# Position fields in two VectorE operations, the node shift and the window flags in one selection matmul, and side work spread over the units

**Profiler page.** How to read it: one execution, slowest core, us unless ns; L and a number is a source line. 1 busy time by engine, 2 the same in 40 slices (tenths; PEclk the granted TensorE clock), 3 DMA queues, 4 the chain that set the end, 5 groups by cost and what they waited for, 6 DMA issues and landing times.

```text
span 1224.3 us, 16326 instructions; the slowest of 8 cores (1218.3 to 1224.3 us)
## 1 busy us (share of the span) xinstructions
PE 1148.6 (94%) x5110; PEld 624.9 (51%) x5110; DVE 847.4 (69%) x1417; ACT 728.1 (59%) x1016; POOL 355.8 (29%) x303
## 2 busy tenths in 40 slices
PE   3697999999999999998999999999999999999997
PEld 1563545555544555444555544445556655455463
DVE  6655778854888954878985487878994668766352
ACT  2266646766666767654666766576755776666231
POOL 1000325532232332232543223234332323334200
PEclk9798989999999999998999998999999999999998
DMA  5505444532544442544553244476552356544021
GB/s 127 144 6 162 137 129 116 161 96 79 147 130 138 136 108 81 149 122 112 138 145 112 78 143 110 135 188 171 124 158 83 109 137 180 139 134 134 18 54 28
DMA packets 71260, 146.87 MB, mean 120 GB/s; under 512 B 17492, under 2 KB 36200, under 8 KB 71048
## 3 DMA queue, kind: packets, MB, share of 16 engines
q1 hardware_dynamic: 71176, 145.83, 44.0%
HBM read 129.70 MB, written 16.09 MB: 119 GB/s over the span
## 4 chain that ended last, share of the span: by engine, by line
PE 83%; DVE 9%; issue 3%; ACT 2%; DMA 2%; SPq 0%; DVEq 0%; POOLq 0%; ACTq 0%
PE ring L944 30%; PE ring L947 28%; PE ps_acc L916 4%; PE ring L784 4%; PE ring L901 2%; PE ring L818 2%; PE ring L929 2%; DVE early L1564 2%; PE ring L744 1%; PE ring L723 1%; DVE fields L1314 1%; PE ring L850 1%; DMA spread<-rows_d 1%; PE ring L756 1%; PE ring L773 1%
## 5 line engine op out<-in xcount | busy, mean ns | idle before, releaser
L535 POOL TENSOR_TENSOR early<-early 128x392 f32<-128x392 f32 (+3 forms) x288 | 350.5, 1217 | 796.2 <-DVE early L1564 780.0
L944 PE MATMUL ring<-early,tab 128*128 128x392 f32 (+3 forms) x1152 | 501.7, 518 | 12.1 <-DVE early L1551 12.1
L947 PE MATMUL ring<-early,tab 128*128 128x392 f32 (+3 forms) x1152 | 485.7, 504 | 0.0
L1564 DVE SCALAR_TENSOR_TENSOR early<-early,ring 128x392 f32<-128x392 f32 (+3 forms) x576 | 314.5, 565 | 234.4 <-PE ring L947 219.4
L947 PEld LDWEIGHTS ring<-early,tab 128*128 128x128 f32 x1152 | 221.9, 193 | 171.2 <-issue 41.8
L944 PEld LDWEIGHTS ring<-early,tab 128*128 128x128 f32 x1152 | 208.1, 192 | 181.0 <-issue 88.4
L1177 ACT ACTIVATE early<-spread,y_bias 128x784 f32<-128x784 f32 (+1 forms) x288 | 264.2, 965 | 33.9 <-POOL early L535 28.8
L1169 ACT ACTIVATE early<-spread,y_bias 128x784 f32<-128x784 f32 (+1 forms) x144 | 139.9, 972 | 84.2 <-PE ring L947 68.7
L1170 ACT ACTIVATE early<-early,ones 128x784 f32<-128x784 f32 (+1 forms) x144 | 140.4, 975 | 4.7
L1551 DVE TENSOR_SCALAR early<-early 128x784 f32<-128x784 f32 (+1 forms) x144 | 137.3, 953 | 5.0
L1549 DVE TENSOR_SCALAR early<-spread,y_bias 128x784 f32<-128x784 f32 (+1 forms) x144 | 97.2, 675 | 5.0 <-DVE tab L1492 1.7
(11 more groups left out here) (169 smaller groups left out, 773.8 us busy)
## 6 DMA issues: line engine op xcount, KB each, us to landing
spread<-rows_d SPq DMA_DIRECT2D x192, 392.0 KB, 4.4
spread<-rows_d SPq DMA_DIRECT2D x64, 448.0 KB, 4.9
spread<-rows_d SPq DMA_DIRECT2D x48, 196.0 KB, 4.1
rows_d<-fields SPq DMA_DIRECT2D x96, 55.1 KB
spread<-rows_d SPq DMA_DIRECT2D x16, 224.0 KB, 3.6
rows_d<-fields SPq DMA_DIRECT2D x32, 63.0 KB
point_d<-u SPq DMA_DIRECT2D x4, 406.0 KB, 3.5
u<-point_d SPq DMA_DIRECT2D x4, 406.0 KB
```

Of the source, the lines that this page charges most:

```text
L535: nc.gpsimd.tensor_tensor(live(s, sums[:, s // QUAD % 2, s % QUAD, :]), live(s, weight_y[:, s // 2 % 2, 0, s % 2, :]), live(s, weight_y[:, ...
L944: nc.tensor.matmul(live(s, bank), tab[:, scene, 0, j * 128:(j + 1) * 128], live(s, clamp_x[:, s // 2 % 2, 0, s % 2, :]), start=True, stop= ...
L947: nc.tensor.matmul(live(s, bank), tab[:, scene, 1, j * 128:(j + 1) * 128], live(s, clamp_x[:, s // 2 % 2, 1, s % 2, :]), start=False, stop ...
L1564: v.scalar_tensor_tensor(rows, rows, 1.0, live(s, bank), ALU.min, ALU.mult)\
```

**Old kernel.**

- median of 3 runs: 1226.44 us (1225.96 to 1238.36)
- profiled execution, own time: 1226.03 us
- its span, slowest core: 1224.3 us (cores 1218.3 to 1224.3)
- mean granted TensorE clock of the cores: 0.971 to 0.975 of full speed
- busy: TensorE, VectorE, ScalarE, GpSimd: 1148.6, 847.4, 728.1, 355.8 us
- chain that ended last, by engine: PE 83%, DVE 9%

**Computes.**

```python
def deform_conv(x, wp, bp, wc):
    b, c, h, w = x.shape                       # (.., 32, 56, 29): 9 taps
    offset = conv2d(x, wp, 1) + bp[None, :, None, None]
    xpad = jnp.pad(x, ((0, 0), (0, 0), (1, 1), (1, 1)))
    ...
    p = p0[None] + p_n[None, :, None, None] + offset
    p = jnp.transpose(p, (0, 2, 3, 1))
    qf = jax.lax.stop_gradient(jnp.floor(p))
    qltx = jnp.clip(qf[..., :N], 0, Hp - 1)
    qrbx = jnp.clip(qf[..., :N] + 1, 0, Hp - 1)
    ...
    px = jnp.clip(p[..., :N], 0, Hp - 1)
    g_lt = (1 + (qltx - px)) * (1 + (qlty - py))
    ...
    xo = g_lt[:, None] * gather(qltx, qlty) + ...   # four neighbours
    return conv2d(xo, wc, 1, stride=KS)

amp3, amp1 = deform_conv(amp, wp_a, bp_a, wc_a), conv2d(amp, w1_a, 0) + b1_a
pha3, pha1 = deform_conv(pha, wp_p, bp_p, wc_p), conv2d(pha, w1_p, 0) + b1_p
```

**Modification.** Four things are done.

- The offset convolution's output has 28 field rows in the place of 18: 9 for x, 9 for y, the 9 for y once more (for the window flags) and a constant row. The 1x1 convolution's 32 channels follow from channel 32 on; with padding it is 64 channels before and after.
- The fields take two VectorE operations in one piece: a comparison with the mirror (a scaled Relu of ScalarE) that writes all flags in bf16, and the minimum. Before, there were four operations in two pieces: side flag, minimum, window flag, and a shift by seven nodes.
- The shift by seven nodes stands in the selection matrix of the flags, and one bf16 flag matmul is left of two.
- The order of side work: before, one piece went with each unit for as long as pieces were ready, and the second pair's "back" came last in the same list. Now the 176 pieces of scenes, offsets, amplitude and phase are spread over the units up to 200, and the 76 pieces of pre 0, back 0 and pre 1 over the units 201 to 284; back 1 follows the units.

```diff
--- before.py
+++ after.py
...
-PT = OFF + C
-PTP = 64
+WINDOWS = OFF
+ONE = WINDOWS + TAPS
+POINTS = 32
+PTP = POINTS + C
...
-    side = [job for job in WOVEN for _ in range(STEPS[job[0]] - opened.get(job, 0))]
+    pieces = [[job for job in jobs for _ in range(STEPS[job[0]] - opened.get(job, 0))] for jobs in WOVEN]
+    totals = [len(jobs) for jobs in pieces]
...
-    def piece():
+    def piece(side):
...
-        moved = piece() or moved
+        for side, total, (first, last) in zip(pieces, totals, SPANS):
+            due = total * min(max(units - first, 0), last - first) / (last - first)
+            if side is pieces[1] and pieces[0]:
+                continue
+            if total - len(side) < due or side is pieces[0] and not moved:
+                moved = piece(side) or moved
         assert moved
-    for job in dict.fromkeys(side):
+    for job in dict.fromkeys(pieces[0] + pieces[1] + [("back", 1)]):
...
-WOVEN = [("scene", 0, 0, 0), ("off", 0, 0), ("scene", 0, 0, 1), ("pha", 0), ("off", 0, 1), ("scene", 0, 1, 0), ("scene", 0, 1, 1), ("amp", 1),
-         ("off", 1, 0), ("scene", 1, 0, 0), ("scene", 1, 0, 1), ("pha", 1), ("off", 1, 1), ("scene", 1, 1, 0),
-         ("scene", 1, 1, 1),
-         ("pre", 0), ("back", 0), ("pre", 1), ("back", 1)]
...
+WOVEN = [[("scene", 0, 0, 0), ("off", 0, 0), ("scene", 0, 0, 1), ("pha", 0), ("off", 0, 1), ("scene", 0, 1, 0), ("scene", 0, 1, 1), ("amp", 1),
+         ("off", 1, 0), ("scene", 1, 0, 0), ("scene", 1, 0, 1), ("pha", 1), ("off", 1, 1), ("scene", 1, 1, 0),
+         ("scene", 1, 1, 1)],
+         [("pre", 0), ("back", 0), ("pre", 1)]]
+SPANS = [(-8, 200), (201, len(UNITS) - 4)]
...
-        flag_sel_p = sb("flag_sel_p", [128, 128])
-        flag_sel = flag_sel_p[:, :].bitcast(BF16).rearrange("p (f m) -> p f m", f=2)
+        flag_sel_p = sb("flag_sel_p", [128, 64])
+        flag_sel = flag_sel_p[:, :].bitcast(BF16)
...
-        flags_s = rest[:, 0:2 * NMAX].bitcast(BF16).rearrange("p (m f n) -> p m f n", m=2, f=2)
-        mirror = rest[:, 2 * NMAX:4 * NMAX].rearrange("p (m n) -> p m n", m=2)
-        rows_s = rest[:, 4 * NMAX:].rearrange("p (m n) -> p m n", m=2)
+        flags_s = rest[:, 0:NMAX].bitcast(BF16).rearrange("p (m n) -> p m n", m=2)
+        mirror = rest[:, NMAX:3 * NMAX].rearrange("p (m n) -> p m n", m=2)
+        rows_s = rest[:, 3 * NMAX:].rearrange("p (m n) -> p m n", m=2)
...
                             nc.tensor.matmul(bank[:, 0:size], row_sel[row, :],
                                              place_a[row, b * IPX + lo:b * IPX + lo + size], start=True, stop=False)
-                            nc.tensor.matmul(bank[:, 0:size], flag_sel[row, 0, :], flags_s[row, i % 2, 0, 0:size],
-                                             start=False, stop=False)
-                            nc.tensor.matmul(bank[:, 0:size], flag_sel[row, 1, :], flags_s[row, i % 2, 1, 0:size],
+                            nc.tensor.matmul(bank[:, 0:size], flag_sel[row, :], flags_s[row, i % 2, 0:size],
...
-                                part = slice(c2 * PTP, c2 * PTP + OFF)
+                                part = slice(c2 * PTP, c2 * PTP + POINTS)
                                 w0 = O_COLS[i] + 4 * c2
                                 k = min(w0 + 4, O_COLS[i + 1]) - w0
-                                to = place_a[row:row + OFF, :].rearrange("p (b w h) -> p w b h", b=PB, w=KW)
+                                to = place_a[row:row + POINTS, :].rearrange("p (b w h) -> p w b h", b=PB, w=KW)
...
-                                             ACT.Relu, bias=limit[rows, 0:1], scale=-1.0).then_inc(mirror_ready, 1)
+                                             ACT.Relu, bias=limit[rows, 0:1], scale=limit[rows, 2:3]).then_inc(mirror_ready, 1)
...
-            def side_flag(m, place, flags, rows):
-
-                v.tensor_scalar(flags[:, 0], place, limit[rows, 1:2], 0.5, ALU.is_ge, ALU.subtract)
+            def fold_field(m, place, flags, rows):
+
+                other = mirror[rows, m % 2, 0:columns(m)[1]]
                 dve.wait_ge(mirror_ready, m + 1)
-                link(v.tensor_tensor(place, place, mirror[rows, m % 2, 0:columns(m)[1]], ALU.min))
-
-            def window_flag(place, flags, rows):
-
-                link(v.tensor_scalar(flags[:, 1], place, limit[rows, 2:3], None, ALU.is_ge))
-                v.scalar_tensor_tensor(place, flags[:, 1], -7.0, place, ALU.mult, ALU.add).then_inc(field_ready, 1)
+                v.scalar_tensor_tensor(flags, place, limit[rows, 1:2], other, ALU.subtract, ALU.is_ge)
+                v.tensor_tensor(place, place, other, ALU.min).then_inc(field_ready, 1)
...
-                        if part < PARTS:
+                        if not odd and part < PARTS:
                             m = PARTS * i + part
                             lo, size = columns(m)
-                            place = place_a[rows, b * IPX + lo:b * IPX + lo + size]
-                            flags = flags_s[rows, m % 2, :, 0:size]
                             dve.wait_ge(place_ready, (th * NB + br) * OFILLS + part + 1)
-                            if odd:
-                                window_flag(place, flags, rows)
-                            else:
-                                side_flag(m, place, flags, rows)
+                            fold_field(m, place_a[rows, b * IPX + lo:b * IPX + lo + size],
+                                       flags_s[rows, m % 2, 0:size], rows)
...
-    row_sel, flag_sel = np.zeros((4, 32, 128)), np.zeros((4, 32, 2, 128))
+    row_sel, flag_sel = np.zeros((4, 32, 128)), np.zeros((4, 32, 128))
...
-                flag_sel[:, n, 0, to] = sides[side % 2]
-                flag_sel[:, TAPS + n, 0, to] = sides[side // 2]
-                flag_sel[:, TAPS + n, 1, to] = 32.0 if second else -32.0
-                flag_sel[:, OFF, 0, to] = -128.0 if second else -64.0
+                flag_sel[:, n, to] = sides[side % 2]
+                flag_sel[:, TAPS + n, to] = sides[side // 2]
+                flag_sel[:, WINDOWS + n, to] = 32.0 if second else -32.0
+                flag_sel[:, ONE, to] = (-64.0 if second else -32.0) - (sides[side % 2] + sides[side // 2]) / 2
         row_sel[:, TAPS + n, ROWS_Q + n] = 1.0
+        flag_sel[:, WINDOWS + n, ROWS_Q + n] = -7.0
...
+    steep = 2.0 ** 24
     limit = np.zeros((4, 32, 3))
-    limit[:, 0:TAPS], limit[:, TAPS:OFF] = (TX, TX / 2, 2.0 ** 20), (TY, TY / 2, 8.0)
-    limit[:, OFF:] = 0.0, 0.0, 2.0 ** 20
+    limit[:, 0:TAPS], limit[:, TAPS:OFF] = (TX, 0.0, -1.0), (TY, 0.0, -1.0)
+    limit[:, WINDOWS:ONE] = -(TY - 8) * steep, 8.0, steep
...
-    pos_wh[2, TAPS:OFF] = b3 - sj
-    pos_ww[0:2, TAPS:OFF] = np.ones(TAPS), FAR * sj
+    for first in (TAPS, WINDOWS):
+        pos_wh[2, first:first + TAPS] = b3 - sj
+        pos_ww[0:2, first:first + TAPS] = np.ones(TAPS), FAR * sj
...
-        w_off[2, :, br, 2, OFF:PT] = w1[:, :, 0, 0].T
+        w_off[:, :, br, :, WINDOWS:ONE] = w_off[:, :, br, :, TAPS:OFF]
+        w_off[2, :, br, 2, POINTS:PTP] = w1[:, :, 0, 0].T
         b_off[:, 0:OFF, br] = f["L1_conv_bp_" + s].reshape(2, TAPS)[:, TAP_ORDER].reshape(OFF)
-        b_off[:, OFF:PT, br] = f["L1_conv_b1_" + s]
+        b_off[:, WINDOWS:ONE, br] = b_off[:, TAPS:OFF, br]
+        b_off[:, POINTS:PTP, br] = f["L1_conv_b1_" + s]
...
```

More of the change, by code:

```diff
@@ L291, in build @@
         gn_rows = sb("gn_rows", [128, 2 * C])
-        fields = sb("fields", [128, 2 * ROW + PB * IPX + 6 * NMAX])
+        fields = sb("fields", [128, 2 * ROW + PB * IPX + 5 * NMAX])
         polar = fields[0:PH, 0:2 * ROW]
@@ L1083, in stage @@
                                 lo, hi = O_COLS[i] + 4 * c2, min(O_COLS[i] + 4 * c2 + 4, O_COLS[i + 1])
-                                ins = cp(s_pt[br][:, lo:hi, :], ps[:, c2, 0:hi - lo, OFF:PT])
+                                ins = cp(s_pt[br][:, lo:hi, :], ps[:, c2, 0:hi - lo, POINTS:PTP])
                             if i == OFILLS - 1:
@@ L1627, in constants @@
                 row_sel[:, n, to] = 1.0
-                flag_sel[:, n, 0, to] = sides[side % 2]
-                flag_sel[:, TAPS + n, 0, to] = sides[side // 2]
-                flag_sel[:, TAPS + n, 1, to] = 32.0 if second else -32.0
-                flag_sel[:, OFF, 0, to] = -128.0 if second else -64.0
+                flag_sel[:, n, to] = sides[side % 2]
+                flag_sel[:, TAPS + n, to] = sides[side // 2]
+                flag_sel[:, WINDOWS + n, to] = 32.0 if second else -32.0
+                flag_sel[:, ONE, to] = (-64.0 if second else -32.0) - (sides[side % 2] + sides[side // 2]) / 2
         row_sel[:, TAPS + n, ROWS_Q + n] = 1.0
+        flag_sel[:, WINDOWS + n, ROWS_Q + n] = -7.0
     out["row_sel"] = row_sel.reshape(128, 128)
-    out["flag_sel"] = halves_packed(flag_sel.reshape(128, 256))
+    out["flag_sel"] = halves_packed(flag_sel.reshape(128, 128))
     node = (np.arange(128) // C)[:, None] + 4 * np.arange(2)[None, :]
```

**After the run.** The edit saved 3.4% of the run time.

The changed kernel took 1187.83 us in the median of four runs (1186.34 to 1190.73). The ratio to the kernel before is 0.966, with a 95% interval from 0.9602 to 0.9719. Against the 1226.44 us of before that is 38.6 us less. The ratio of these two medians is 0.9685; the interval is wide because one of the three runs of before took 1238.36 us. In some executions the cores of one die show a lower clock and the time is some per cent longer; the medians and differences given from here on leave those out. The traces agree with the times: the span of the slowest core went from 1224.3 to 1186.5 us, by 37.8 us.

The account below looks back on a forecast made before the run. The prediction took TensorE to bound the kernel where the change acts. Waits, flag matmul and clock summed to 1226.4 - 17 - 5.5 - 2 = 1202 us, range 1187 to 1220.

Parts of the forecast that it names:

- TensorE bounds the kernel: Where the change acts, TensorE sets the pace: 2.9 us a unit with nothing woven in, 3.7 us among the scenes' pieces.
- The waits, 15 to 18 us back: TensorE's 19.6 us in nine waits for a field's last VectorE operation: 15 to 18 us back, some reappearing behind other VectorE work.
- One flag matmul less, 5 to 6 us: One of the two flag matmuls goes; they start 0.2 us apart, so 32 of them are worth 5 to 6 us.
- The clock, 2 us: Granted clock was 0.95 from 500 to 600 us; fewer waits may keep it up, estimated at 2 us.
- The spreading is near neutral: Spreading side work moves pieces into the last 36 units and out of earlier ones; TensorE's total stays the same.
- What stands behind the units: The 94 us behind the units do not change.
- The way to a slower time: Waits only move to table work or ring banks, last 36 units slow to 3.6 us: about 1240 us; slower, chance 0.06.

**Why the prediction was right in its direction and too small in its size.**

The forecast was 1202 us, in a range from 1187 to 1220, and the time was 1187.83 us, at the very edge. The gain was 38.6 us where 24.5 us were forecast. That it stayed inside the range is partly luck: with the new fields and the old order of side work, so without a price of the spreading that the forecast did not have, the kernel took 1183.06 us, which is below the range.

**The main cause: fields that are ready one piece earlier.** Before, the last two VectorE operations on a position field stood in the piece after the first two, behind six operations on the scene's table and the weighting of a unit, and TensorE waited for them: 19.6 us in nine waits, and its clock fell after several of them. With nothing changed but the place, all four operations in the earlier piece and no work taken away, the kernel took 1190.07 us against 1224.20 us on the same chip. That is 34.1 us, and no wait for a field was left. With the new two operations kept in the later piece, and the old order of side work, it took 1207.46 us and waited 13.0 us for fields; with both in the earlier piece, 1183.06 us. So the place is worth 24 to 34 us, by what else is there. The lighter work (two VectorE operations and a flag matmul fewer) is worth 1190.07 - 1183.06 = 7.0 us where the field is early, and 1224.20 - 1207.46 = 16.7 us where it is late. A part of what the place brings is that the field's last operation also gets shorter there, 558 ns for 1264: 0.7 us in each of nine waits, an estimate of at most 6 of the 19.6 us. No run parts this from the field's being early. The forecast had 551 ns for it as well, and after the change it took 550.

**TensorE bounds the kernel: right.** Four more flag matmuls for each field, 128 in all, whose results are overwritten, added 17.3 us, about 4 us either way, to the kernel with the new fields and the old order.

**The waits, 15 to 18 us back, some of them reappearing behind other VectorE work: right.** The waits for fields went from 19.6 us to none, and all TensorE's waits from 130 to 1130 us from 23.6 to 8.0 us, which is 15.6 us. TensorE's whole idle time fell by 19.8 us, from 75.7 to 55.9. The one long new wait, of 4.9 us near 850 us, is described below.

**One flag matmul less, 5 to 6 us: if anything a little too high.** The measured cost of such a matmul is 0.135 us, so 32 are worth 4.3 us, give or take 1 us. Their spacing in the trace was 0.16 to 0.19 us between neighbours.

**The clock, 2 us: this is the step that failed.** It was right that fewer waits keep the clock up, but the term was mis-sized. It was guessed from the one stretch of 500 to 600 us, whose clock of 0.95 alone stands for 5 us, and the other drops were not summed. Before, the drops between 130 and 1130 us cost 13.6 us, after the change 3.4 us. That is 10.2 us won among the units. Over the whole span it is (1 - 0.971) x 1224.3 = 35.5 us against (1 - 0.981) x 1186.5 = 22.5 us, so 13.0 us won. The other 3 us lie in the inverse FFT behind the units, where no wait for a field stands:

```profile
1151.00:1224.30 73.30, 63.41 (x779) 36.50 (x778) 25.88 (x60) 16.82 (x32) 1.00 (x1) 0.88 0.17 41
1116.00:1186.50 70.50, 60.96 (x778) 35.16 (x778) 25.71 (x60) 16.84 (x32) 1.00 (x1) 0.93 0.18 43
```

The first row is the kernel before, the second the kernel after (start:end, length, busy PE, PEld, DVE, ACT, POOL with instructions, clock, DMA share, GB/s). What the clock costs there goes from 3.8 to 8.8 us over the cores of before and from 0.0 to 9.7 us over those of after, so these 3 us may only be which core was slowest, and are not shown to come from the change. With 21 dummy matmuls put into seven of the waits of the kernel before, and no field ready earlier by it, the kernel took 1213.63 us, 12.3 us less than the 1225.91 us beside it. So in this kernel a wait of TensorE costs its own length and, through the clock, on average more than half as much again: 13.6 us for 19.6 us of waits. The Trainium skill, in "TensorE: Matmul & The Clock Gate", section "Part 1: The HAM clock gate", says that a monitor halves TensorE's clock when the engine has been idle and restores it when it has been busy. The traces and the filled waits agree, though not every wait was followed by a drop: the one of 2.9 us near 775 us left the clock of the slowest core at 1.00.

The sum then closes: 19.8 us of idle time, 13.0 us of clock and 4.3 us of flag matmuls are 37.1 us, beside 37.8 us between the two spans. The clock is given in thousandths, which leaves about 1 us open. These are two single executions, each read on its own slowest core.

**The spreading is near neutral: not settled, and it has a price that the forecast did not name.** With the old fields it brings 4.7 us (ratio 0.9955, 0.9941 to 0.997). With the new fields it may cost some: the kernel took 1187.83 us with it and 1183.06 us without it, on kernels before of 1226.44 and 1224.20 us, and the ratios, 0.966 and 0.9662, leave several us open either way. The last 36 units took 3.2 us each (144 records of the unit's second matmul in the 116 us up to 1116 us) in place of 3.0 (149 records in the 111 us up to 1151 us). What stands behind the units hardly changed, as forecast, but it is 73 us in the kernel before and not 94: the units end at 1151 us.

The price shows in the traces. Near 834 us the load of the sampled amplitude (u<-samp_d) took 15.4 us to land, VectorE stood 7.6 us for it, and TensorE then waited 4.9 us for the clamps that VectorE does next. The chain of waits of the kernel after there (start, duration):

```profile
833.85 15.37 DMA u<-samp_d
...
850.71 0.64 DVE early L1550
...
851.38 0.58 DVE early L1552
...
852.09 1.65 PE ring L953 x2
```

L953's pair of fp32 matmuls for a unit takes 1.65 us here, at half the clock; the clock's mean from 850 to 860 us is 0.66. With the new fields and the old order, no wait for the clamps was longer than 1.6 us among the units, and the clock was 1.00 in all windows up to 1110 us. The spreading does this by itself: with the old fields and only the new order, VectorE stood 8.2 us for that load on the slowest core in place of 3.2 us, and TensorE waited 5.5 us for the clamps. It does not come on every core. In the changed kernel VectorE stood 5.9 to 9.0 us for the load on cores 0, 1, 3, 4 and 7, TensorE waited 3.1 to 6.3 us for the clamps, and the units ended between 1112.7 and 1116.0 us. On cores 2, 5 and 6 it was 1.4 to 2.6 us, 1.1 us, and an end between 1105.3 and 1107.3 us. In the kernel before and with the new fields in the old order, VectorE stood 2.1 to 4.2 us for it on every core. So it is the slowest cores that pay for the late load. Why it lands so late in the new order was not tried.

**The way to a slower time** was that the waits would only move to the table's VectorE work or to the ring of banks, while the last 36 units slow down to 3.6 us. It did not come about: TensorE's waits from 130 to 1130 us fell to 8.0 us in the changed kernel, to 7.7 us with the old order of side work, and to 9.3 us where only the place of the four operations was changed.

**What to carry to other kernels.**

When an engine that sets the pace waits for a small operation, look first at what stands between the parts of that operation in the other engine's order. Moving it in front of unrelated work can be worth more than making it cheaper: moved alone it brought 34.1 us here, made lighter alone (with one flag matmul less) 16.7 us, and the second added only 7.0 us to the first. Spreading side work can make a load late that was in time before, so look at the waits of the slowest cores afterwards. For TensorE, sum the granted clock over small windows as well as the waits, because each wait may be paid again in the matmuls behind it.

**What the runs showed of the hardware.**

A VectorE operation with two inputs in SBUF took more than twice its time when GpSimd was in a tensor_tensor at its start. In the kernel before, the last operation on a field (L1314) took 1.24 to 1.43 us in the 30 of 32 cases in which it overlapped GpSimd's tensor_tensor (L535), and 0.56 and 0.61 us in the two without overlap. Placed in the earlier piece it overlapped in none of the 32 and took 0.55 to 0.62 us. The minimum of the changed kernel's fields shows the same: with the two new operations in the later piece it took 1372 ns in the median, and in the earlier 551 ns (old order of side work in both). There it still met L535's counterpart in 6 of 32 cases, and took 1.43 to 1.44 us in these. In the kernel before, the L1314 at 521.63 us starts 0.35 us after an L535 and ends 0.42 us after it, while the L1313 just ahead of it, with one tensor input, takes 0.41 us beside the same L535. The order brings the two together: the weighting of a unit (L1564) releases GpSimd, and the later piece follows directly.

The Trainium skill, in "SBUF — State Buffer", section "SBUF: two separate sides", says that VectorE, in an operation with two SBUF inputs, and GpSimd lock a shared pair of ports for a whole instruction, and whichever comes second waits. The traces agree with that.

The clock did not fall after every wait, and not after the same ones on each core. TensorE's wait of 2.9 us for a field, near 775 us, was followed by a drop on one core and not on another. The windows of 770 to 780 us in the kernel before, first on the slowest core:

```profile
770.00:780.00 10.00, 7.11 (x23) 3.69 (x22) 9.18 (x19) 4.50 (x7) 2.67 (x3) 1.00 0.35 104
```

And on core 0:

```profile
770.00:780.00 10.00, 7.12 (x17) 3.20 (x18) 6.89 (x12) 2.17 (x3) 2.20 (x2) 0.66 0.32 53
```
